# Transformer stack on eight cores: attention's operand stacking, order of work and following norm are rewritten

## The edit

Heads 0 and 1 are put in place by 12 one-hot products on PE, summed over the three parts, and four copies out of PSUM (one on DVE, three on ACT). The other 14 heads go by 12 transfers instead of 48. The one-hot matrices are built once by GpSimd in the mixture of experts ahead of the first attention, behind the clearing of the stacks. The schedule is now in ticks of one head: four maxima, two pairs of scores, one step of values, with the turns of maxima and of values at a tick's end; the second pass starts 6 ticks behind the first one, where it was 8 heads. The addition of the values' bias comes behind seven maxima on DVE, and the additions of the output bias and of beta go from DVE to GpSimd. In the norm after the first attention, four ACT steps, one GpSimd product and one DVE addition become eight fused DVE steps of one token tile each, four of them ahead of the root.

```diff
-                    rows = env["w_in"][:, a:a + 1].rearrange("(d g j) o -> g d j o", d=HD, g=HG)
-                    for g in range(HG):
+                    rows = env["w_in"][:, a:a + 1].rearrange("(d h) o -> d h o", d=HD)
+                    for parts, heads in SETS:
...
+FIRST_HEADS = 2
+SETS = [(slice(0, HD * FIRST_HEADS), slice(0, FIRST_HEADS)), (slice(HD * FIRST_HEADS, P), slice(FIRST_HEADS, AH))]
+PLACES = [(side, part, h) for part in range(3) for side in range(2) for h in range(FIRST_HEADS)]
-    LAG = 2
-    LAST = HG + LAG + 1
+    LAG = 6
+    MAXIMA = HG * TPG
+    LAST = MAXIMA + LAG + 2
...
 def clear_stacks(pool, env, first):
+    if first:
+        pool.memset(env["places"][:, :].bitcast(F32), 0.0).then_inc(env["places_cleared"], 1)
...
+        for i, (side, part, h) in enumerate(PLACES):
+            to = env["places"][:, i * P:(i + 1) * P].rearrange("p (d r) -> p d r", d=HD)
+            for r in range(len(BESIDE)):
+                if BESIDE[r][side] == part:
+                    pool.tensor_copy(to[:, :, r:r + 1], own[:, :, h:h + 1])
...
         def _(sp):
+            for part in range(3):
+                sp.wait_ge(q_step, (2, 4, 5)[part])
+                stack(qparts, Qs, part, 0)
+                sp.wait_ge(k_step, (2, 4, 5)[part])
+                stack(kparts, Ks, part, 1)
             for g in range(HG):
-                for part in range(3):
-                    stack(sp, qparts, Qs, part, g, 0)
-                    stack(sp, kparts, Ks, part, g, 1)
+                sp.wait_ge(free, RING[("mt", g)] + RB + 1)
+                sp.dma_start(Qs[len(beside):len(beside) + 3, g * JH:g * JH + JH, :], mT[:, g % 2, :]).then_inc(mrows[g], 16)
...
         def _(pool):
+            pool.tensor_tensor(rows, rows, w("bo" + sfx).unsqueeze(1).to_broadcast([P, TPG, D]), ALU.add).then_inc(biased, 1)
+            if not causal:
+                pool.tensor_tensor(X[:, :, :], X[:, :, :], w("beta1").unsqueeze(1).to_broadcast([P, TPG, D]), ALU.add).then_inc(biased, 1)
...
         def _(pe):
+            for part in range(3):
+                for side, parts, steps in ((0, qparts, q_step), (1, kparts, k_step)):
+                    pe.wait_ge(steps, (2, 4, 5)[part])
+                    for h in range(FIRST_HEADS):
+                        i = PLACES.index((side, part, h))
+                        mm = pe.matmul(place_bank(side, h), env["places"][:, i * P:(i + 1) * P], parts[SETS[0][0], part, :],
+                                       start=(part == 0), stop=(part == 2))
...
+            for t in range(T.LAST):
+                k, maxima = T.second(t), list(T.first(t))
+                if k is not None:
+                    scores(k, 0)
+                for n in maxima[:2]:
+                    maximum(n)
+                if k is not None:
+                    scores(k, 1)
+                if T.second(t - 1) is not None:
+                    values(T.second(t - 1))
+                for n in maxima[2:]:
+                    maximum(n)
+                if T.turned_maxima(t) is not None:
+                    turn_maxima(T.turned_maxima(t))
+                if T.turned_values(t) is not None:
+                    turn_values(T.turned_values(t))
...
         def _(act):
+            act.wait_ge(picked, 3)
+            act.activation(Ks[:, 0, :], place_bank(1, 0), ACT.Identity, bias=minus[:, :]).then_inc(placed, 1)
+            act.wait_ge(picked, 4)
+            act.activation(Qs[:, 1, :], place_bank(0, 1), ACT.Copy).then_inc(placed, 1)
+            act.activation(Ks[:, 1, :], place_bank(1, 1), ACT.Identity, bias=minus[:, :]).then_inc(placed, 1)
...
 def norm_after_attention(env, name):
+            for t in range(NT):
+                i = dve.scalar_tensor_tensor(XN[:, t, :], XN[:, t, :], MV[:, t, 0:1], w("gamma1"), ALU.subtract, ALU.mult)
+            i.then_inc(scaled, 1)
             inverse_roots(dve, column(1), ve[:, :], sd[:, :], r0[:, :], t0[:, :], rstd[:, :], d, root_ready)
-            step(dve.scalar_tensor_tensor(shift[:, :], column(0), -1.0, rstd[:, :], ALU.mult, ALU.mult))
-                step(dve.tensor_tensor(X[:, rows, :], X[:, rows, :], XN[:, rows, :], ALU.add))
+            for t in range(NT):
+                i = dve.scalar_tensor_tensor(X[:, t, :], XN[:, t, :], rstd[:, t:t + 1], X[:, t, :], ALU.mult, ALU.add)
-                act.activation(XN[:, t, :], XN[:, t, :], ACT.Identity, bias=shift[:, t:t + 1], scale=rstd[:, t:t + 1]).then_inc(normed, 1)
-                pool.tensor_tensor(XN[:, rows, :], XN[:, rows, :], w("gamma1").unsqueeze(1).to_broadcast([P, TPG, D]), ALU.mult).then_inc(scaled, 1)
```

More of the change, by code:

```diff
@@ L873, in _ @@
                 for x, name in enumerate(BIASES):
-                    act.activation(env["WQ"][:, x, :].rearrange("p (g d j) -> p g d j", g=HG, d=HD),
-                                   w("w" + name[1:]).rearrange("p (d g j) -> p g d j", d=HD, g=HG), ACT.Copy)
+                    for cols, heads in SETS:
+                        act.activation(env["WQ"][:, x, cols].rearrange("p (d h) -> p d h", d=HD),
+                                       w("w" + name[1:]).rearrange("p (d h) -> p d h", d=HD)[:, :, heads], ACT.Copy)
         @block.gpsimd
@@ L1249, with first, second, turned_maxima @@
 BIASES = ("bq1", "bk1", "bq3", "bk3")
+FIRST_HEADS = 2
+SETS = [(slice(0, HD * FIRST_HEADS), slice(0, FIRST_HEADS)), (slice(HD * FIRST_HEADS, P), slice(FIRST_HEADS, AH))]
+BESIDE = [(pq, pk) for pq, n in Q_REPEATS for pk in range(n)]
+PLACES = [(side, part, h) for part in range(3) for side in range(2) for h in range(FIRST_HEADS)]
 TWO_MINUS_ONES = float(np.uint32(0xBF80BF80).view(np.float32))
-class Stages:
-    LAG = 2
-    LAST = HG + LAG + 1
+class Ticks:
+    LAG = 6
+    MAXIMA = HG * TPG
+    LAST = MAXIMA + LAG + 2
     @staticmethod
-    def first(s):
-        return s if 0 <= s < HG else None
+    def first(t):
+        return range(4 * t, 4 * t + 4) if t < Ticks.MAXIMA else range(0)
     @staticmethod
-    def second(s):
-        return s - Stages.LAG if 0 <= s - Stages.LAG < HG else None
+    def second(t):
+        return t - Ticks.LAG if 0 <= t - Ticks.LAG < Ticks.MAXIMA else None
     @staticmethod
[L1268 to L1277, removed]
+    def turned_maxima(t):
+        return t // TPG - 1 if t % TPG == 0 and 1 <= t // TPG <= HG else None
+    @staticmethod
+    def turned_values(t):
+        k = t - Ticks.LAG - 1
+        return k // TPG - 1 if k > 0 and k % TPG == 0 else None
 RB = 3
 RING = {}
-for _s in range(Stages.LAST):
-    for _item in Stages.ring(_s):
-        RING[(_s, *_item)] = len(RING)
+def ring_of(t):
+    maxima = [("s1", n) for n in Ticks.first(t)]
+    out = maxima[:]
+    out += [("mt", Ticks.turned_maxima(t))] if Ticks.turned_maxima(t) is not None else []
+    out += [("ot", Ticks.turned_values(t))] if Ticks.turned_values(t) is not None else []
+    out += [("joined", 0), ("out", 0)] if t == Ticks.LAST - 1 else []
+    return out
+for _t in range(Ticks.LAST):
+    for _item in ring_of(_t):
+        RING[_item] = len(RING)
 def attention_tiles(env, ctx):
@@ L1331, in attention @@
         v_ready = sem("v_ready")
-        stacked = [sem(f"stacked{g}") for g in range(HG)]
+        stacked, picked, placed, first_placed = sem("stacked"), sem("picked"), sem("placed"), sem("first_placed")
         full = sem("full")
@@ L1346, in attention @@
         OB = banks[6]
-        ring_bank = lambda s, kind, n=0: banks[(4, 5, 7)[RING[(s, kind, n)] % RB]]
+        ring_bank = lambda kind, n: banks[(4, 5, 7)[RING[(kind, n)] % RB]]
         target = X if causal else XN
         bias_of = lambda name: env["QB"][:, BIASES.index(name):BIASES.index(name) + 1]
[L1352 to L1359, removed]
+        beside = BESIDE
@@ L1361, in _, with stack @@
+        place_bank = lambda side, h: banks[((3, 6), (5, 7))[h][side]]
         @block.sync
         def _(sp):
-            for g in range(HG):
-                for part in range(3):
-                    if g == 0:
-                        sp.wait_ge(q_step, (2, 4, 5)[part])
-                    stack(sp, qparts, Qs, part, g, 0)
-                    if g == 0:
-                        sp.wait_ge(k_step, (2, 4, 5)[part])
-                    stack(sp, kparts, Ks, part, g, 1)
[L1372 to L1376, removed]
+            rows, heads = SETS[1]
+            def stack(parts, of, part, side):
+                for at_row in range(len(beside)):
+                    if beside[at_row][side] == part:
+                        sp.dma_start(of[at_row:P:ROW_STEP, heads, :], parts[rows, part, :]).then_inc(stacked, 16)
+            for part in range(3):
[3 more added lines that the diff above has]
+                stack(kparts, Ks, part, 1)
+            for g in range(HG):
+                sp.wait_ge(free, RING[("mt", g)] + RB + 1)
+                sp.dma_start(Qs[len(beside):len(beside) + 3, g * JH:g * JH + JH, :], mT[:, g % 2, :]).then_inc(mrows[g], 16)
@@ L1402, in _ @@
             pe.wait_ge(masks, 3)
[L1404 to L1479, removed]
```

(201 more changed lines are left out.)

41 lines of the change are left out of this document (24 added, 17 removed).

## The program it belongs to

```python
def _L1_attn_ref(x, wq, bq, wk, bk, wv, bv, wo, bo, gamma, beta, pe):
    x = x + pe[:, :S, :]
    q = (x @ wq + bq).reshape(B, S, H, Hd).transpose(0, 2, 1, 3)
    # k and v in the same way
    scores = jnp.einsum('bhqd,bhkd->bhqk', q, k) / math.sqrt(Hd)
    attn = jax.nn.softmax(scores, axis=-1)
    out = jnp.einsum('bhqk,bhkd->bhqd', attn, v)
    out = out.transpose(0, 2, 1, 3).reshape(B, S, D) @ wo + bo
    h = out + x
    return (h - mean(h)) * rsqrt(var(h) + LN_EPS) * gamma + beta
...
x = x + 0.5 * ffn1(x); x = x + attn1(norm(x)); x = x + 0.5 * ffn1(x)
...
x = x + 0.5 * ffn3(x); x = x + attn3(norm(x)); x = x + 0.5 * ffn3(x)
```

## Where the time went without the edit

| | before |
|---|---|
| time, median of 3 runs | 848.54 us (848.04 to 849.26) |
| the profiled execution's own time | 848.72 us |
| its span on the slowest core (core 5) | 846.9 us, all cores 842.2 to 846.9 |
| busy: PE, DVE, ACT, POOL | 646.0, 522.0, 354.5, 199.2 us |
| mean granted PE clock, core 5 | 0.851 of full speed |
| first attention, first projection to last reading of its output | 497.98 to 588.7 us of the span |
| norm after it | 589.0 to 595.6 us |
| second attention, first projection to turned output | 745.88 to 823.1 us |

### One profiled run, no edit

How to read it: one execution, slowest core, us unless ns; L and a number is a source line. 1 busy time by engine, 2 the same in 40 slices (tenths; PEclk the granted TensorE clock), 3 DMA queues, 4 the chain that set the end, 5 groups by cost and what they waited for, 6 DMA issues and landing times. The chain is left out here.

```text
span 846.9 us, 10780 instructions; the slowest of 8 cores (842.2 to 846.9 us)
## 1 busy us (share of the span) xinstructions
PE 646.0 (76%) x3625; PEld 387.0 (46%) x3625; DVE 522.0 (62%) x1426; ACT 354.5 (42%) x580; POOL 199.2 (24%) x262
## 2 busy tenths in 40 slices
PE   0999678999999996997996948795685506644985
PEld 0785464454455454775883531222352304421543
DVE  5567954778777775543785758652568477255612
ACT  1453436666666653333453310475223422220561
POOL 1200403444443342444741200000013104000000
PEclk9999759999999997998997975798696556658996
DMA  9000000000000000001100001000000000001000
GB/s 282 32 1 0 0 26 1 2 1 2 1 2 1 2 2 0 2 1 46 54 1 0 1 14 52 11 2 0 1 1 0 0 0 1 0 30 46 3 1 13
DMA packets 6527, 13.45 MB, mean 16 GB/s; under 512 B 1768, under 2 KB 5064, under 8 KB 6088
## 3 DMA queue, kind: packets, MB, share of 16 engines
q1 hardware_dynamic: 6040, 9.77, 3.7%
q10 hardware_dynamic: 432, 2.99, 1.1%
HBM read 9.25 MB, written 0.26 MB: 11 GB/s over the span
## 5 line engine op out<-in xcount | busy, mean ns | idle before, releaser
L1531 ACT ACTIVATE a_Pb<-PS 128x1024 f32<-128x1024 f32 (+3 forms) x64 | 53.7, 865 | 86.0 <-PE PS L1441 43.2
L1586 DVE TENSOR_REDUCE a_mx<-PS 128x1 f32<-128x512 f32 (+3 forms) x128 | 67.2, 581 | 34.9 <-PE PS L1424 21.3
L1422 PE MATMUL PS<-Ks,Qs 128*128 128x512 bf16 (+3 forms) x128 | 47.9, 418 | 18.8 <-issue 14.6
L1847 PE MATMUL PS<-XT,W 128*128 128x512 f32 (+1 forms) x112 | 61.9, 665 | 0.0
L476 ACT ACTIVATE r_gates<-PS,W 128x256 f32<-128x256 f32 x96 | 41.0, 473 | 46.2 <-PE PS L433 44.1
L2180 DVE TENSOR_TENSOR XN<-XN,PS 128x1024 f32<-128x1024 f32 x32 | 38.7, 1211 | 20.3 <-ACT ms_xt L1992 17.7
L427 PE MATMUL PS<-XT,W 128*128 128x256 f32 x192 | 49.3, 395 | 1.2 <-DMA own_slot<-own 1.2
L1439 PE MATMUL PS<-Qs,Ks 128*128 128x512 bf16 (+3 forms) x128 | 36.6, 361 | 16.3 <-issue 14.5
L433 PE MATMUL PS<-r_c,W 128*128 128x256 f32 x192 | 47.8, 386 | 0.0
L1999 ACT ACTIVATE XN<-PS 128x1024 f32<-128x1024 f32 x32 | 32.9, 1029 | 23.6 <-PE PS L1879 23.5
L427 PEld LDWEIGHTS PS<-XT,W 128*128 128x128 f32 x192 | 37.9, 199 | 7.3 <-DMA own_slot<-own 1.6
(11 more groups left out here) (395 smaller groups left out, 1581.2 us busy)
## 6 DMA issues: line engine op xcount, KB each, us to landing
W<-w ACTq DMA_DIRECT2D x1, 1900.0 KB, 16.3
W<-w SPq DMA_DIRECT2D x1, 1900.0 KB, 20.0
WE<-e SPq DMA_DIRECT2D x1, 1536.0 KB, 10.6
Qs<-a_qparts SPq DMA_DIRECT2D x48, 32.0 KB
Ks<-a_kparts SPq DMA_DIRECT2D x48, 32.0 KB
X<-x SPq DMA_DIRECT2D x2, 512.0 KB, 7.6
X<-x ACTq DMA_DIRECT2D x2, 512.0 KB, 7.8
r_w_raw<-q SPq DMA_DIRECT2D x1, 560.0 KB, 7.5
```

The source lines that it names most:

```text
L1422: mm = pe.matmul(bank[:, 0:cols], Qs[:, h, qt * P:(qt + 1) * P], Ks[:, h, 0:cols], start=True, stop=not causal)
L1531: act.activation(Pb[:, kt % 2, 2 * pair:2 * pair + 2, q0:N], PS[:, 2 * pair:2 * pair + 2, q0:N], ACT.Exp).then_inc(exped, 1)
L1586: take(s, kind, n, lambda bank: dve.tensor_reduce(mx[:, s % 2, qt * JH + j:qt * JH + j + 1], bank[:, 0:cols], AX_X, ALU.max))
L1847: pe.matmul(banks[6 + (7 * v + k) % 2][0:rows, :], env["W"][:, a:a + rows], XT[:, bass.ds(b * N, N)], start=True, stop=True).then_inc(p1_f ...
```

## A guess before measuring

The prediction took the issue queue, not an engine, to bound the kernel. First attention 9.7, causal attention 10.3 and norm 1.7, less 1.0 for GpSimd's copies, gave 20.7 us saved, or about 827 us, range 818 to 837 us.

## On the chip

Faster: a run takes 1.7% less time than it did.

The changed kernel takes 833.48 us (832.83 to 835.42, 4 runs) against 848.54 us for the kernel before in the same measurement: a ratio of 0.9826, 95% interval 0.9803 to 0.9848, so 15.1 us faster. Now and then the cores of one die run at a lower clock and the time is some per cent longer; every median here leaves such runs out. The trace of the changed kernel is of core 3, the one of before of core 5; the times of both attentions are therefore taken from each one's own first projection.

The account below looks back on a forecast made before the run.

Parts of the forecast that it names:

- The issue queue bounds the start of the second pass: Both attentions: turned maxima's transfer stands behind 48 stacking transfers of 0.59 us; PE idles 5.0 and 9.5 us.
- The scores start 10 and 12 us earlier: Second pass: scores start near 524.5 us in the first attention, 10 us earlier, and near 769.5 in the causal one, 12 earlier.
- the 2 us forecast: First pass: one-hot products and three copies replace the wait for landing; the first maximum moves forward by about 2 us only.
- the 24 maxima behind it: First attention, ahead of the scores: twenty-four maxima at 0.58 us each take about 14.5 us.
- its way to a slower end: 112 KB transfers need 2 us or more each, heads 2 to 15 wait, clock drops: about 853 us; slower: 0.04.
- Two ticks moved from the second pass alone into the stretch with both passes give back 1.3 and 1.8 us: Both attentions: ten ticks carry both passes instead of eight, taking about 1.3 us (first) and 1.8 us (causal) off the gain.
- The slow ticks behind the stall go away, 1 us more: First attention, behind PE's stall ahead of the scores: 1 us more gained for the slow ticks.
- The norm saves 1.7 us: Norm: loses ACT's 1.65 us, GpSimd's 1.26 and an addition of 0.69, gains eight DVE steps, about 2 us: 1.7 saved.
- GpSimd's 24 copies cost 1 us: Block ahead of the first attention: clearing until 487.7 us, then 24 copies of about 0.2 us outlast other work: 1 us lost.

## Afterwards

### Why the direction was right and the size a third too large

The change gains because the turned maxima of the first group of heads, which the second pass needs before it can start, no longer stand behind the stacking transfers in one issue queue, and because the one-hot products, which put heads 0 and 1 in place on PE, give the first pass work until the larger transfers have landed. Before, 48 transfers of 0.59 us kept that queue busy until 532 and 780 us; PE then stood idle for 5.0 and 9.5 us, and the second pass started 36.4 and 35.9 us behind the first projection of its attention. Now it starts after 28.5 and 26.5 us. Two runs show it from both sides. With the transfer of those maxima alone moved to ACT's queue, and nothing else of the change, the old kernel took 833.0 us (ratio 0.980, where the whole change has 833.5 us and 0.983). Its second pass started 5.2 and 8.3 us earlier; the way from the scores to the output was another 3.3 us shorter, with the first scores at full clock where they had run at half. With 36 idle transfers of 32 KB put into the queue of the changed kernel, the gain was gone: 853.5 us, against 849.2 for the kernel before on the same chip.

The prediction's steps, one by one:

- **The issue queue bounds the start of the second pass.** Right, as just said.
- **The scores start 10 and 12 us earlier.** They started 7.9 and 9.4 us earlier (7.0 and 9.5 by the medians of eight cores). This is the step that failed in size. The first maximum came forward by 3.5 and 3.6 us, more than the 2 us forecast, and the products, counted at half clock and 0.43 us each, ran at a granted clock of 0.95, two of them in 0.60 us. But the 24 maxima behind it were counted at 0.58 us each without a gap. After the eighth, PE waited 4.7 and 4.9 us for the transfers of heads 2 to 15. The forecast had kept slow large transfers as its way to a slower end, at 2 us or more each, and left them out of the sum. The wait it named came, but the twelve transfers took 13.7 us from the first issue to their use, 1.1 us each, so that it cost a part of the gain and not all of it. With those heads sent in two sets, so that 0.6 MB and not 1.3 MB had to land first, the wait fell to 0.2 us and the time to 827.4 us. That this is the number that was forecast is partly luck, as other terms were off too.
- **Two ticks moved from the second pass alone into the stretch with both passes give back 1.3 and 1.8 us.** In the causal attention they gave back more. With the second pass 8 ticks (steps of one head) behind the first again and not 6, the way from the first scores to the output was 1.3 and 4.3 us shorter (medians of eight cores; on the traced cores 2.4 and 5.9 us; the one of the changed kernel started its causal second pass at half clock and took 1.6 us more than the median), and the kernel took 831.3 us, no slower. With 6 ticks the waits of the score matmuls for a group's rows add up to 13.8 us over both attentions; with 8 the profile puts none to them. The shorter lag brought nothing.
- **The slow ticks behind the stall go away, 1 us more.** Only on some cores. The first scores ran at half clock on every core before; now on six of eight cores in each attention they run at full clock, and the traced core, which is the slowest, still has half clock in both.
- **The norm saves 1.7 us.** It saved 1.8: 5.26 us before, 3.47 after.
- **GpSimd's 24 copies cost 1 us.** They cost nothing: they took 0.13 us each, not 0.2, and ended 0.9 us ahead of DVE's last step in that block. The forecast's own figures, 487.7 us and 24 times 0.2, end at 492.5 us and would have given 0.1 us, not 1.

Summed: 20.7 us forecast (which from 848.5 gives 827.8, not 827), 15.1 measured. The two attentions gave 7.0 and 4.9 us on the traced cores instead of 9.7 and 10.3, and that outweighs the 1 us that GpSimd did not cost.

The one-hot products, which the forecast priced at about 2 us in each attention, carry more. Without them, with all 16 heads by 12 transfers of 128 KB, the changed kernel took 848.4 us (ratio 0.998): PE waited 16.6 and 15.0 us for the first maximum. The old kernel with nothing but 12 such transfers took 846.2 us (ratio 0.995). Large transfers free the queue, but deliver the first group late; the products give PE and DVE work for that time. The parts therefore don't add: the freed queue pays only where something else feeds the first pass. Between these last two kernels lie the new order of work, the shorter lag, the moved additions and the new norm; together they brought nothing, though the norm alone is 1.8 us shorter. What the order of work inside a tick brings by itself was not tried.

The Trainium skill, page "DMA: Bandwidth & Descriptors", section "Rules for kernel authors", says that spreading transfers over several issuing engines gives no bandwidth and saves only issue time. The run with the one transfer on ACT's queue agrees on the issue time, which is what the move saved; no run here tests the bandwidth. The same section advises putting many small transfers together into a large one. Here the measurement decides otherwise where a consumer waits for the first part: 12 transfers in place of 48 brought 0.5% by themselves, and the first maximum came 8 us later.

### What to carry to other kernels

Look at what stands in a queue ahead of a small transfer on which a later stage waits, and at the time at which the queue reaches it, before a schedule is rebuilt; moving one such transfer is the cheapest thing to try. When transfers are put together, count when the first consumer's part lands, and not only the issues saved: send first what is needed first. A shorter lag between two passes moves work into the stretch that is already the fullest; here the waits for the data between the passes took back what the earlier start gave. And look at every core before a stretch of the slowest one is explained: here the granted clock at the start of the second pass differed from core to core.

### What the runs showed of the hardware

Copies from SBUF to SBUF with rows of 1 KB landed far behind their issue once they were large: with 12 transfers the time from the end of the last issue to the first product that used them was about 1.5 us at 32 KB each, 1.6 us at 48 KB, 5.8 to 7.1 us at 112 KB (the eight cores) and 8.6 to 9.5 us at 128 KB (both attentions of the traced cores), while an issue took about 0.6 us whatever the size. Over such a stretch the profile gives 91 to 103 GB/s at a mean DMA share of 0.47, and for the small ones 53 GB/s at 0.16.

Two DVE casts of the first attention became five to six times as long where GpSimd added at the same time. The timeline of the changed kernel, start, length and operation:

```profile
497.41 1.26 POOL L1407 TENSOR_TENSOR own_XN<-own_XN,W 128x512 f32<-128x512 f32 x1 [6.64 <-POOLq L249]
497.51 1.24 DVE L1587 CAST a_idb<-W 128x128 bf16<-128x128 f32 x1 [2.29 <-PEq L249]
498.63 1.26 POOL L1409 TENSOR_TENSOR own_X<-own_X,W 128x512 f32<-128x512 f32 x1
498.68 1.30 DVE L1588 CAST a_mnT<-W 128x128 bf16<-128x128 f32 x1
```

Before, with nothing running on GpSimd, these casts took 0.23 and 0.22 us:

```profile
498.16 0.23 DVE L1545 CAST a_idb<-W 128x128 bf16<-128x128 f32 x1 [2.29 <-PEq L249]
498.30 0.22 DVE L1546 CAST a_mnT<-W 128x128 bf16<-128x128 f32 x1
```

DVE's first step on q started 3.2 us behind the first projection instead of 2.2 us. So moving the bias additions to GpSimd delayed the step on q, and with it the first stacking transfer, by 1 us in the first attention. The causal one has one addition there; it stretched one cast to 1.29 us, and the step on q started as early as before (2.2 us). What the delay costs the kernel is not shown: the first maximum comes 9.1 us behind the first projection in the first attention and 8.9 us in the causal one, which has no such delay. The Trainium skill, page "SBUF — State Buffer", section "Who interferes with whom", says that GpSimd and some DVE operations, casts among them, share a pair of ports that one of them holds for its whole instruction; the casts that end with GpSimd's additions agree.
